# A two-direction LSTM on one core of eight: summing the partial products in PSUM and folding three gates into one tanh

## What was changed

In the recurrent stage the two weight parts become two matmuls of 256 columns that add into the same PSUM columns (64 matmuls per direction and step in place of 32). The turned result has 256 columns, in which two partial products per gate value are left; one VectorE addition joins them, and a second operation multiplies by the weights' scale and adds the input straight from `zx`. ScalarE no longer lays out the input. One tanh with scale 0.5 covers i, f and g (sigmoid(x) = (1 + tanh(x/2))/2; g comes doubled), and the cell lies beside g, so one VectorE operation forms (1 + tanh) times g and times the cell; the factors of two pile up in the cell, which the next operation and the cell's tanh undo. The first step skips matmul, transpose and sums. VectorE's order of the two directions is interleaved anew. In the stage ahead the input is no longer scaled: the activation multiplies by the constant 1 or 2, and the bias is doubled at the stage's start.

```diff
@@ stage experts @@
-                                                 ACT.Identity, scale=scale(Z_DOUBLED if g >= 6 else Z_PLAIN), bias=core.wh_bias[:, n:n + 1])
+                                                 ACT.Identity, scale=2.0 if g >= 6 else 1.0, bias=core.wh_bias[:, n:n + 1])
@@ stage expert_lstm @@
-    WIDE = 2 * 256
+    O, INNER = slice(0, G1), slice(G1, COLS)
+    IN_KEEP, NEW_OLD = slice(G1, 3 * G1), slice(3 * G1, 5 * G1)
+    WIDE = 256
-        "p (d k e x j c) -> p d k e j x c", d=2, k=EH, e=NE, j=4, c=64)
+        "p (d k e x j w u) -> p d k e j w x u", d=2, k=EH, e=NE, j=4, w=2, u=32)
 # TensorE, for each step and direction
                         for n in range(EH * NE):
                             k, e = divmod(n, NE)
-                            for j in range(4):
-                                mm = pe.matmul(ps[32 * j:32 * j + 32, d, 0:WIDE], ht[d][:, k, 32 * e:32 * e + 32], parts[:, d, k, e, j, :, :],
-                                               start=(n == 0), stop=(n == EH * NE - 1), tile_position=(0, 32 * j))
+                            for w in range(2):
+                                for j in range(4):
+                                    mm = pe.matmul(ps[32 * j:32 * j + 32, d, 0:WIDE], ht[d][:, k, 32 * e:32 * e + 32], parts[:, d, k, e, j, w, :, :],
+                                                   start=(n == 0 and w == 0), stop=(n == EH * NE - 1 and w == 1), tile_position=(0, 32 * j))
 # ScalarE
-                    act.copy(zt[d][:, :, PLANES - 1, :], zx[:, d, at(t, d), :].rearrange("p (x r) -> p x r", r=R)).then_inc(s_zx[d], 1)
-                            act.activation(z[d][:, gate], z[d][:, gate], ACT.Sigmoid, scale=unscale).then_inc(s_gate[d], 1)
-                        act.activation(tc[d][:, :], cell[d][:, :], ACT.Tanh).then_inc(s_tc[d], 1)
+                    take = lambda cols: z[d][:, cols] if t else zx[:, d, at(0, d), cols]
+                    act.activation(z[d][:, INNER], take(INNER), ACT.Tanh, scale=0.5).then_inc(s_gate[d], 1)
+                    act.activation(z[d][:, O], take(O), ACT.Sigmoid).then_inc(s_gate[d], 1)
+                    act.activation(tc[d][:, :], z[d][:, COLS:COLS + G1], ACT.Tanh, scale=2.0 ** -(t + 1)).then_inc(s_tc[d], 1)
 # VectorE
-                    dve.transpose(zt[d][:, :, 0:PLANES - 1, :].rearrange("p x w r -> p x (w r)"),
-                                  ps[:, d, 0:WIDE].rearrange("p (x c) -> p x c", c=(PLANES - 1) * R)).then_inc(s_turned[d], 1)
-                        dve.tensor_reduce(z[d][:, gate].rearrange("p (x r) -> p x r", r=R),
-                                          zt[d][:, gate.start // R:gate.stop // R, :, :].rearrange("p x w r -> p x r w"),
-                                          AX.X, ALU.add).then_inc(s_z[d], 1)
+                    dve.transpose(turned[d][:, :], ps[:, d, 0:WIDE]).then_inc(s_turned[d], 1)
+                    both_parts = turned[d][:, :].rearrange("p (x w r) -> p x w r", w=2, r=R)
+                    dve.tensor_tensor(tiles(z[d][:, 0:COLS]), both_parts[:, :, 0, :], both_parts[:, :, 1, :], ALU.add).then_inc(s_sum[d], 1)
+                    dve.scalar_tensor_tensor(z[d][:, 0:COLS], z[d][:, 0:COLS], unscale, zx[:, d, at(t, d), :], ALU.mult, ALU.add).then_inc(s_z[d], 1)
-                    dve.scalar_tensor_tensor(g, g, -0.5, i, ALU.add, ALU.mult).then_inc(s_in[d], 1)
-                    dve.tensor_tensor(kept[d][:, :], cell[d][:, :], f, ALU.mult).then_inc(s_in[d], 1)
-                    dve.scalar_tensor_tensor(cell[d][:, :], g, 2.0, kept[d][:, :], ALU.mult, ALU.add).then_inc(s_c[d], 1)
+                    dve.scalar_tensor_tensor(pair[d][:, :], z[d][:, IN_KEEP], 1.0, z[d][:, NEW_OLD], ALU.add, ALU.mult).then_inc(s_in[d], 1)
+                    dve.scalar_tensor_tensor(z[d][:, COLS:COLS + G1], pair[d][:, 0:G1], 2.0 ** t, pair[d][:, G1:2 * G1], ALU.mult, ALU.add).then_inc(s_c[d], 1)
 # VectorE's order in a step
-                    gates(t, 0)
-                    new_cell(t, 0)
-                    new_state(t, 0)
-                    turn(t, 1)
-                    gates(t, 1)
-                    new_cell(t, 1)
-                    if t + 1 < NPOS:
-                        turn(t + 1, 0)
-                    new_state(t, 1)
+                    if t:
+                        turn(t, 0)
+                        sum_parts(t, 0)
+                        add_input(t, 0)
+                    new_cell(t, 0)
+                    if t:
+                        turn(t, 1)
+                    state_parts(t, 0)
+                    if t:
+                        sum_parts(t, 1)
+                    second_part(t, 0)
+                    if t:
+                        add_input(t, 1)
+                    new_cell(t, 1)
+                    state_parts(t, 1)
+                    second_part(t, 1)
```

More of the change, by code:

```diff
@@ L144, in __init__ @@
         self.r4 = sb("region4", [D, (WH_BLOCKS + 1) * WH_BLOCK])
-        self.wh_max, self.wh_scale, self.wh_bias = sb("wh_max", [D, WH_PIECES + 1]), sb("wh_scale", [D, 5]), sb("wh_bias", [D, 2 * NE * 8])
+        self.wh_max, self.wh_scale, self.wh_bias = sb("wh_max", [D, WH_PIECES + 1]), sb("wh_scale", [D, 3]), sb("wh_bias", [D, 2 * NE * 8])
     def sem(self, ctx, name):
@@ L1093, in expert_front @@
             "max_turned", "scale_step", "scales_made", "scales_spread", "scales_ready", "first_parts", "second_parts", "newton_step"))
-        scale_row, bits = sb("scale_row", [1, 8]), sb("bits", [1, 4], U32)
-        PLAIN, DOUBLED, UNSCALE, Z_PLAIN, Z_DOUBLED = range(5)
+        s_gate_bias = sem("gate_bias_doubled")
+        scale_row, bits = sb("scale_row", [1, 5]), sb("bits", [1, 4], U32)
+        PLAIN, DOUBLED, UNSCALE = range(3)
         scale = lambda i: core.wh_scale[:, i:i + 1]
@@ L1259, in _ @@
                     if e == 0:
-                        pe.wait_ge(s_row, 5)
-                        pe.matmul(ps[:, 7, 0:5], core.ones[0:1, :], scale_row[:, 0:5], start=True, stop=True).then_inc(s_wide, 1)
+                        pe.wait_ge(s_row, 3)
+                        pe.matmul(ps[:, 7, 0:3], core.ones[0:1, :], scale_row[:, 0:3], start=True, stop=True).then_inc(s_wide, 1)
                     encode(encode1)
@@ L1344, in keep_gates @@
                         act.wait_ge(s_z_mm, UNITS * e + u + 1)
+                        if e == 0 and u == 0:
+                            act.wait_ge(s_gate_bias, 1)
                         for i, g in enumerate(tiles):
@@ L1486, in make_scales @@
                     dve.wait_ge(s_max, 1)
-                    step.link(dve.tensor_reduce(scale_row[:, 5:6], ps[0:1, 7, 0:D], AX.X, ALU.max))
-                    step.link(dve.tensor_scalar(scale_row[:, 6:7], scale_row[:, 5:6], 2.0 ** -20, None, ALU.max))
-                    step.link(dve.tensor_scalar(bits[:, 0:1], scale_row[:, 6:7].bitcast(U32), 0x7f800000, None, ALU.bitwise_and))
+                    step.link(dve.tensor_reduce(scale_row[:, 3:4], ps[0:1, 7, 0:D], AX.X, ALU.max))
+                    step.link(dve.tensor_scalar(scale_row[:, 4:5], scale_row[:, 3:4], 2.0 ** -20, None, ALU.max))
+                    step.link(dve.tensor_scalar(bits[:, 0:1], scale_row[:, 4:5].bitcast(U32), 0x7f800000, None, ALU.bitwise_and))
                     step.link(dve.tensor_scalar(bits[:, 1:2], bits[:, 0:1], 0x7f800000, None, ALU.bitwise_xor))
                     power, inverse = (bits[:, i:i + 1].bitcast(F32) for i in range(2))
-                    for i, src, k in ((PLAIN, inverse, 12), (DOUBLED, inverse, 13), (UNSCALE, power, -28), (Z_PLAIN, inverse, 27),
-                                      (Z_DOUBLED, inverse, 28)):
+                    for i, src, k in ((PLAIN, inverse, 12), (DOUBLED, inverse, 13), (UNSCALE, power, -28)):
                         dve.tensor_scalar(scale_row[:, i:i + 1], src, 2.0 ** k, None, ALU.mult).then_inc(s_row, 1)
@@ L1497, in keep_scales @@
                     dve.wait_ge(s_wide, 1)
[L1498 to L1504, removed]
-                newton, step = Chain(dve, s_newton), Chain(dve, s_step)
+                    dve.tensor_copy(core.wh_scale[:, :], ps[:, 7, 0:3]).then_inc(s_scale, 1)
+                newton, step = Chain(dve, s_newton), Chain(dve, s_step)
+                gates = lambda ap: ap.rearrange("p (x g) -> p x g", g=GT)
+                el_bias = core.vec("el_bias", 0, 2 * NE * GT)
+                for x, times in ((slice(0, 6), 1.0), (slice(6, 8), 2.0)):
+                    ins = dve.tensor_scalar(gates(core.wh_bias[:, :])[:, :, x], gates(el_bias)[:, :, x], times, None, ALU.mult)
+                ins.then_inc(s_gate_bias, 1)
                 step.link(wh_maximum(core, dve, WH_PIECES - 1))
@@ L1547, in expert_lstm @@
     COLS = 4 * G1
-    PLANES = 5
-    PARTED = (slice(G1, COLS), slice(0, G1))
-    WIDE = 2 * 256
+    O, INNER = slice(0, G1), slice(G1, COLS)
+    IN_KEEP, NEW_OLD = slice(G1, 3 * G1), slice(3 * G1, 5 * G1)
+    WIDE = 256
     HSTEP = 32 + BATCH
@@ L1558, in expert_lstm @@
```

(94 more changed lines are left out.)

## The program it belongs to

```python
def _lstm_dir(x, Wi, Wh, b):
    def step(carry, xt):
        h, c = carry
        zg = xt @ Wi + h @ Wh + b
        i, f, g, o = jnp.split(zg, 4, axis=-1)
        c = jax.nn.sigmoid(f) * c + jax.nn.sigmoid(i) * jnp.tanh(g)
        h = jax.nn.sigmoid(o) * jnp.tanh(c)
        return ((h, c), h)
    ...
# for each of 4 experts, h of 49 positions:
hf = _lstm_dir(h, wif, whf, bf)
hb = _lstm_dir(h[:, ::-1], wibk, whbk, bbk)[:, ::-1]
```

## Where the time went without the edit

| what | value |
|---|---|
| three timed runs | 882.81, 886.84, 890.71 us (median 886.84) |
| profiled execution: span of the slowest core (core 2) | 891.1 us |
| spans of all cores in it | 870.3 to 891.1 us |
| PE busy over the span | 638.1 us (72%) |
| VectorE (DVE) busy | 581.5 us (65%) |
| ScalarE (ACT) busy | 342.3 us (38%) |
| first and last transpose of the recurrent stage (L1614) start at | 332.8 and 643.1 us |
| granted TensorE clock, 383 to 625 us | 1.00 of full speed |

### Its profile

How to read it: one execution, slowest core, us unless ns; L and a number is a source line. 1 busy time by engine, 2 the same in 40 slices (tenths; PEclk the granted TensorE clock), 3 DMA queues, 4 the chain that set the end, 5 groups by cost and what they waited for, 6 DMA issues and landing times. The chain is left out here.

```text
span 891.1 us, 14822 instructions; the slowest of 8 cores (870.3 to 891.1 us)
## 1 busy us (share of the span) xinstructions
PE 638.1 (72%) x5729; PEld 464.8 (52%) x5729; DVE 581.5 (65%) x1439; ACT 342.3 (38%) x908; POOL 93.6 (11%) x169
## 2 busy tenths in 40 slices
PE   4795365576999886665656565666599589799777
PEld 2585255465889772222222222222299349798666
DVE  1377799757744528888888888888821455365643
ACT  2234655124657663333333333333333334222233
POOL 0000155211231200000000000000000000630200
PEclk9897589888888878899999999999989798899979
DMA  9990000001132138000000000000099002595200
GB/s 265 334 351 19 0 0 1 0 1 65 49 113 95 48 117 286 1 1 2 1 2 1 2 2 2 1 1 2 1 283 307 0 1 89 120 273 175 64 0 5
DMA packets 13744, 68.66 MB, mean 77 GB/s; under 512 B 1520, under 2 KB 4970, under 8 KB 10474
## 3 DMA queue, kind: packets, MB, share of 16 engines
q1 hardware_dynamic: 13674, 67.72, 23.4%
HBM read 67.56 MB, written 0.15 MB: 76 GB/s over the span
## 5 line engine op out<-in xcount | busy, mean ns | idle before, releaser
L1587 PE MATMUL banks<-region,el_ht 128*32 128x512 f16 x3136 | 194.0, 391 | 121.8 <-DVE el_ht L1642 118.9
L1587 PEld LDWEIGHTS banks<-region,el_ht 128*32 128x32 f16 x3136 | 76.0, 98 | 239.6 <-DVE el_ht L1642 167.8
L1604 ACT ACTIVATE el_z<-el_z,wh_scale 128x96 f32<-128x96 f32 x196 | 64.6, 350 | 180.3 <-DVE el_z L1622 180.3
L1622 DVE TENSOR_REDUCE el_z<-el_zt 128x96 f32<-128x480 f32 x98 | 64.9, 706 | 1.7
L1622 DVE TENSOR_REDUCE el_z<-region 128x96 f32<-128x480 f32 x98 | 64.2, 697 | 0.0
L2183 PE MATMUL banks<-h,region 128*128 128x196 f32 x320 | 60.6, 341 | 1.8 <-DMA region<-in_m_w 1.5
L2183 PEld LDWEIGHTS banks<-h,region 128*128 128x128 f32 x320 | 56.6, 199 | 2.5 <-issue 1.8
L1237 PE MATMUL banks<-region 128*128 128x196 f32 x256 | 55.3, 377 | 0.2 <-ACT region L1348 0.2
L1237 PEld LDWEIGHTS banks<-region 128*128 128x128 f32 x256 | 51.3, 222 | 1.5 <-issue 0.9
L829 PE MATMUL banks<-region,ident 128*128 128x196 f32 x128 | 29.9, 386 | 26.4 <-POOL region L928 22.8
L2244 DVE TENSOR_TENSOR region<-m_sg,banks 128x392 f32<-128x392 f32 x40 | 22.5, 561 | 32.9 <-ACT m_sg L2232 32.9
(11 more groups left out here) (412 smaller groups left out, 1186.6 us busy)
## 6 DMA issues: line engine op xcount, KB each, us to landing
region<-in_m_w SPq DMA_DIRECT2D x16, 960.0 KB, 12.9
region<-in_moe_w SPq DMA_DIRECT2D x4, 2048.0 KB, 25.0
region<-in_el_wi SPq DMA_DIRECT2D x8, 1024.0 KB, 4.9
region<-in_el_wh SPq DMA_DIRECT2D x4, 2048.0 KB, 31.2
region<-in_eb_w SPq DMA_DIRECT2D x4, 1920.0 KB, 16.7
region<-m_comb SPq DMA_DIRECT2D x16, 392.0 KB
region<-in_ef_w SPq DMA_DIRECT2D x4, 1024.0 KB, 8.7
region<-m_comb SPq DMA_DIRECT2D x16, 98.0 KB
```

The lines of the kernel that those rows point to most:

```text
L1587: mm = pe.matmul(ps[32 * j:32 * j + 32, d, 0:WIDE], ht[d][:, k, 32 * e:32 * e + 32], parts[:, d, k, e, j, :, :], start=(n == 0), stop=(n = ...
L1604: act.activation(z[d][:, gate], z[d][:, gate], ACT.Sigmoid, scale=unscale).then_inc(s_gate[d], 1)
L1622: dve.tensor_reduce(z[d][:, gate].rearrange("p (x r) -> p x r", r=R), zt[d][:, gate.start // R:gate.stop // R, :, :].rearrange("p x w r -> ...
```

## Forecast, written ahead of the run

VectorE bounded the recurrent step; afterwards one direction's loop through the matmuls would. 48 steps save 1.23 us each (59 us), the first 2 more, low-clock steps give some 5 back: 832 us expected, range 812 to 854.

## Timing with the edit

New time over old: 0.922, so faster.

The kernel takes 817.0 us (median of 815.0, 815.8, 818.1 and 833.5) where it took 885.0: 0.922 of the time before, 95% interval 0.917 to 0.928. The profiled execution took 815.8 us, the span of its slowest core, core 6, is 812.9 us; the eight cores lie between 802.3 and 812.9 us.

A forecast was written before the change was run, and what follows sets the result against it.

The forecast's parts named there:

- The twice as many matmuls cost nothing: TensorE, recurrent stage: 64 matmuls of 256 columns stream the same columns as before, 27 ns each with loads looking reachable.
- the prediction's rival: TensorE, recurrent stage: 64 load-matmul pairs cost 60 ns each, 7.7 us per step, kernel about 950 us; slower 0.07.
- one direction's loop through the matmuls: Recurrent step: this loop ends last, 5.0 us plus some 0.15 for the other direction's work, in place of 6.38.
- the forecast 3.13: One direction's loop, matmuls to gate activation: matmuls 1.91, transpose 0.44, two additions 0.58, handovers about 0.2 us.
- as now: One direction's loop, from gate activation to the next matmuls: 1.87 us, unchanged from the kernel before.
- the other direction's work: Recurrent step: the other direction's operations in VectorE's fixed order add some 0.15 us to the loop.
- VectorE stops being the limit: Recurrent stage: VectorE falls from about 3.2 to 2.0 us per direction, 4.0 per step, and no longer limits.
- The first step, without matmuls: Start of the recurrent stage: this step saves 2 us more, beyond the 48 other steps.
- the steps at a lower clock: Recurrent steps before 383 us: with TensorE now in the loop, the lower clock gives some 5 us back.

## Looking back

### Why the prediction was right, and where its steps missed

**The main cause.** The two float16 weight parts now add up in PSUM, which takes VectorE's work out of a step that VectorE bounded. Shown both ways: that part alone in the old kernel took the step of both directions from 6.38 to 5.13 us (838.3 us for the kernel); the new kernel without it took 6.79 us per step and 917.3 us, longer than the 885 before. The whole change gives 4.97 us and 817.0 us, with 832 predicted and a range of 812 to 854.

**The twice as many matmuls cost nothing: right in the steady step, not at the start of the stage.** The prediction held that 64 matmuls of 256 columns stream like 32 of 512. In the old kernel with the sum in PSUM alone, 64 took 1.93 us per direction, against 1.91 for the 32 before. That is 30 ns for each pair of weight load and matmul; the prediction's rival, by which a pair costs 60 ns, was not seen. But in the first steps TensorE stalled with no wait that the profile shows: 2.1 us on core 0 after the change, 2.1 to 4.1 us over the eight cores. Every run with 64 matmuls per direction and step has such stalls on every core (1.6 to 6.8 us); the kernel before and both runs with 32 (the new kernel without the sum in PSUM, and with one weight part) have none. Why TensorE stalled was not tested; the DMA engines of core 0 were then busy (0.97) with the weights of a later stage.

**The step length: loop right, size off.** The prediction took one direction's loop through the matmuls as the step, 5.15 us. Measured are 4.97, which is 48 x 0.18 = 8.6 us of the 15 us that the forecast was too high. In direction 0 the matmuls to the next gate activation took 505.50 - 502.32 = 3.18 us, close to the forecast 3.13. The other 1.78 us, from the gate activation to the next matmuls, were forecast as 1.87 "as now" and 0.15 for the other direction's work. The 1.87 was mis-sized. In direction 1, with nothing of direction 0 in the way, it is 504.29 - 502.58 = 1.71 us. The larger share is the activation itself: 283 ns in place of 375, since its scale is now a constant. With the scale read from a tile again and all else as after the change, the step was 5.06 us and the kernel 822.6 us. The Trainium skill's page "ScalarE: Activation LUTs", section "What ACT_TABLE_LOAD costs", states that each operand read as one value per partition adds about 93 ns to an activation; the traces agree, with 375 - 283 = 92 ns.

**"VectorE stops being the limit": only half true.** VectorE's busy time did fall, to 36.9 of 50 us, 3.7 us per step against the 4.0 predicted. But VectorE takes its operations in program order, and between them it waits for ScalarE, about 0.35 us before each cell update and again for one direction's state. Through both directions this order alone lasts 4.81 us. The prediction had counted all of a half step before the change, 3.2 us, as VectorE's work; VectorE was busy for 213.2 of 242 us there (383 to 625 us, core 2), which is 2.8 us per direction, and of its 28.8 idle us 13.9 ended with ScalarE. With 0.9 us of the matmuls moved behind the signal to VectorE, at a granted clock of 1.00, the step became 4.81 us and not the 4.1 that the loop through the matmuls would then take. So two limits lie 0.16 us apart: the loop of direction 0 at 4.97 us, and VectorE's order right behind it. The Trainium skill's page "TensorE: Matmul & The Clock Gate", section "Architectural detail: the array is 16× 32×32, not 1× 128×128", calls ScalarE and VectorE strictly first in, first out; the trace agrees, with a transpose that started at 504.43 us although its matmuls had ended at 503.65.

**The order of VectorE's work: a term not weighed.** The prediction put the other direction's work, in VectorE's fixed order, at 0.15 us and did not weigh the new order against the old. In the new order it was about 0.07 (1.78 against 1.71). With the old order put back into the new kernel the step was 5.17 us and the kernel 825.3 us, so the new order is worth 0.20 us per step. It needs short sums: without the sum in PSUM they take 1.00 us, and direction 1's sum then held up the second part of direction 0's state and with it the matmuls. The rest of the change, the folding of gates and cell above all, gains nothing by itself in the steady step: in the old order the sum in PSUM alone gave 5.13 us, everything but the new order 5.17.

**The first step and the clock.** The first step, without matmuls, saved 4.6 us and not 2: from clearing the state to the first new state, 7.3 us before and 2.7 after on core 0. The prediction gave 5 us back for the steps at a lower clock. The early steps did cost more than before, 7.0 us against 0.3 on core 0, as the granted clock was 0.82 (levels 1.2 and 2.4 GHz) in 22 us of them and TensorE is no longer hidden. But 2.1 of the 7.0 are the stall told above, and part of the low clock comes behind it: the granted clock was 1.00 while TensorE stood idle and 0.50 from 1.2 us after it went on. On core 0 the sum is 48 x 1.41 = 67.7, plus 4.6 for the first step, less 6.7 for the longer early steps, plus 1.7 for the last step's tail (direction 1's state follows direction 0's sooner): 67.3 us, against 317.5 - 250.4 = 67.1 measured.

### What to carry to other kernels

Let PSUM add what VectorE would otherwise add behind a transpose, when TensorE has idle time in the loop and the columns it streams stay the same. After removing work from the limiting engine, don't add up its busy time alone: walk its program order with the waits inside, for that order can be as long as the dependency loop. When a change doubles an engine's instructions, look at the first steps of the stage as well as at the steady one. Place the other chain's operations where an engine waits, and only if they are as short as the wait.

### What the runs showed of the hardware

- Taking matmuls away lowered the granted clock. With 32 matmuls of 256 columns per direction and step it was 0.70 to 0.72 through the stage on core 0 (levels 1.2 and 2.4 GHz); with 32 more that nothing waits for, 1.00. Some of the groups that were left took 1.93 us again in place of 1.06, so the run that only removed matmuls did not show what shorter matmuls are worth.
- VectorE's reductions did not scale with their elements: 480 elements as 96 sums of five took 0.98 us, 512 as 128 sums of four 1.01, but 288 as 96 sums of three 0.48. Why was not tried.
- The scaled addition of 128 columns took 352 ns, the plain one 289. It reads a scalar from a tile and a third operand besides; which of the two costs the time was not separated.
